# Attended values kept by channel and divided by denominators from products with ones

## What was changed

The 16 heads are laid out so that two heads fill a strip of 32 partitions. `V` holds per pair of heads 64 columns: the even head's 16 values, 32 zeros, the odd head's 16 values. The first 32 columns place the even head in the strip's upper half, the last 32 the odd head in its lower half, and the two products accumulate. The attended values of a sequence then take 256 columns of `o_bank` (two chunks of 128 channels), and eight more products with `ones_half` put the denominators of the same channels in the other 256 columns. VectorE takes the reciprocal of those and multiplies straight into `ON`, which is now by channel and double-buffered. The copy into `OE`, its transposes and the transposes of `ON` are gone; ScalarE and VectorE split `ON` for the output projection from SBUF. The order of rows of `Wo` follows. The order of steps on each of the four compute engines, and of the first loads, is written anew.

```diff
 def unit_order():
-    return np.array([(8 * (i // 2) + 2 * j + i % 2) * DK + e
-                     for j in range(NBANK) for i in range(4) for e in range(DK)])
+    return np.array([(8 * (r // 2) + 2 * (2 * c + r % 2) + odd) * DK + e
+                     for c in range(DC) for r in range(4) for odd in range(2) for e in range(DK)])
...
-        V = sb("V", [P, 2, GB, H, 2 * DK])
+        V = sb("V", [P, 2, GB, H // 2, 4 * DK])
+        ones_half = sb("ones_half", [P, 4 * DK])
-        OE = sb("OE", [P, 512])
-        recip = sb("recip", [P, H])
-        ON = sb("ON", [P, GB, D])
+        recip = sb("recip", [P, DC * SEQ])
+        ON = sb("ON", [P, 2, DC, GT])
...
# SyncE: the loads of la_row, lb_row, la_raw now stand ahead of the four bias loads,
# those of the second group's context and x and of wi_raw behind the bias loads
...
# GpSimd, once
-            nc.gpsimd.memset(V[:, :, :, :, :], 1.0).then_inc(const_ready, 1)
+            nc.gpsimd.memset(V[:, :, :, :, :], 0.0).then_inc(const_ready, 1)
+            nc.gpsimd.memset(ones_half[:, 0:DK], 1.0).then_inc(const_ready, 1)
+            nc.gpsimd.memset(ones_half[:, DK:3 * DK], 0.0).then_inc(const_ready, 1)
+            nc.gpsimd.memset(ones_half[:, 3 * DK:4 * DK], 1.0).then_inc(const_ready, 1)
...
# ScalarE
-            def attended(group, b):
-                ...
-                act.activation(OE[:, :], o_bank[:, :], ACT.Copy).then_inc(oe_done, 1)
             def attention_high(group):
-                act.wait_ge(ot_done, g + 1)
+                act.wait_ge(on_done, 2 * g + 2)
-                act.activation(OS[0][:, :, :], chain_bank(g)[:, :].rearrange("p (c t) -> p c t", c=DC),
-                               ACT.Copy).then_inc(o_hi, 1)
+                act.activation(OS[0][:, :, :], ON[:, par, :, :], ACT.Copy).then_inc(o_hi, 1)
...
# VectorE
             def normalise(group, b):
-                dve.wait_ge(tok_done, 2 * g + b + 1)
-                by_head = o_bank[:, :].rearrange("p (h e) -> p h e", e=2 * DK)
-                nc.vector.reciprocal(recip[:, :], by_head[:, :, DK]).then_inc(recip_done, 1)
+                dve.wait_ge(av_done, 2 * g + b + 1)
+                nc.vector.reciprocal(recip[:, :], o_bank[:, DC * SEQ:2 * DC * SEQ]).then_inc(recip_done, 1)
                 dve.wait_ge(recip_done, 2 * g + b + 1)
-                nc.vector.tensor_tensor(ON[:, b, :].rearrange("p (h e) -> p h e", e=DK), by_head[:, :, 0:DK],
-                                        recip[:, :].unsqueeze(2).broadcast_to([P, H, DK]), ALU.mult
-                                        ).then_inc(on_done, 1)
+                nc.vector.tensor_tensor(ON[:, par, :, b * SEQ:(b + 1) * SEQ],
+                                        o_bank[:, 0:DC * SEQ].rearrange("p (c q) -> p c q", q=SEQ),
+                                        recip[:, :].rearrange("p (c q) -> p c q", q=SEQ), ALU.mult).then_inc(on_done, 1)
             def values(group):
                 nc.vector.tensor_copy(
-                    V[:, par, :, :, 0:DK].rearrange("p b h e -> p (b h) e"),
-                    i_bank[1][:, :].rearrange("p (a e) -> p a e", e=DK)).then_inc(v_evac, 1)
+                    V[:, par, :, :, :].rearrange("p b m (s e) -> p (b m) s e", e=DK)[:, :, 0:4:3, :],
+                    i_bank[1][:, :].rearrange("p (m o e) -> p m o e", o=2, e=DK)).then_inc(v_evac, 1)
...
# TensorE
             def attend(group, b):
-                for j in range(NBANK):
-                    for i in range(4):
-                        head = 8 * (i // 2) + 2 * j + i % 2
-                        last = nc.tensor.matmul(o_bank[32 * i:32 * i + 32, j * SEQ:(j + 1) * SEQ],
-                                                V[:, par, b, head, :], PT[:, j, i * SEQ:(i + 1) * SEQ],
-                                                start=True, stop=True)
+                for c in range(DC):
+                    for odd in range(2):
+                        for r in range(4):
+                            j, i = 2 * c + r % 2, 2 * (r // 2) + odd
+                            nc.tensor.matmul(o_bank[32 * r:32 * r + 32, c * SEQ:(c + 1) * SEQ],
+                                             V[:, par, b, 4 * (r // 2) + j, 2 * DK * odd:2 * DK * (odd + 1)],
+                                             PT[:, j, i * SEQ:(i + 1) * SEQ], start=(odd == 0), stop=(odd == 1),
+                                             skip_group_check=True)
+                for odd in range(2):
+                    for r in range(4):
+                        i = 2 * (r // 2) + odd
+                        last = nc.tensor.matmul(o_bank[32 * r:32 * r + 32, DC * SEQ:2 * DC * SEQ],
+                                                ones_half[:, 2 * DK * odd:2 * DK * (odd + 1)],
+                                                PT[:, r % 2:NBANK:2, i * SEQ:(i + 1) * SEQ], start=(odd == 0),
+                                                stop=(odd == 1), skip_group_check=True)
                 last.then_inc(av_done, 1)
-            def attended_by_token(group, b):
-                ...
-            def attention_transposed(group):
-                ...
```

More of the change, by code:

```diff
@@ L338, in _ @@
                              ).then_inc(setup_la, 16)
+            sp.wait_ge(bias_stored, 16)
+            for c in range(DC):
+                for odd in range(2):
+                    src = bass.AP(bias_scratch.tensor, (8 * c + odd) * 2 * SEQ,
+                                  [[1, SEQ], [4 * SEQ, 4], [1, SEQ]])
+                    sp.dma_start(bias[:, :, 2 * c + odd, :], src).then_inc(bias_ready, 16)
+            sp.wait_ge(mask_stored, 16)
+            load_mask(0, 0)
+            sp.dma_start(CT[:, 1, :, :], ctx_v[1]).then_inc(ctx_loaded[1], 16)
+            sp.dma_start(XL[:, 1, :, :], xt_v[1]).then_inc(xt_loaded[1], 16)
+            sp.dma_start(wi_raw[:, :, :], wi_t.rearrange("(c p) f -> p c f", p=P)).then_inc(setup_wi, 16)
+            sp.dma_start(XS[:, 1, :, :], x_v[1]).then_inc(x_loaded[1], 16)
             for e in range(TOPK):
@@ L485, in step @@
                     lower(near[0], 0, 0)
+                    lower(near[0], 0, 1)
+                if near[-2]:
+                    hidden_low(near[-2], 0)
                 if near[1]:
                     query_input_low(near[1])
[L488 to L491, removed]
+                if near[-2]:
+                    hidden_low(near[-2], 1)
+                    hidden_low(near[-2], 2)
+                    hidden_low(near[-2], 3)
                 if near[0]:
@@ L507, in step @@
                     lower(near[0], 1, 3)
+                if near[-1]:
+                    second_deviation(near[-1])
+                if near[1]:
+                    first_deviation(near[1])
                 if near[2]:
@@ L525, in prologue @@
                 lower(whole[0], 1, 3)
-                first_deviation(whole[1])
+                pool.wait_ge(sub_done, 8)
+                expert_step_low(0)
+                pool.wait_ge(step_split, 3)
                 context_low(whole[2])
+                query_input_low(whole[2])
                 lower(whole[1], 0, 0)
@@ L574, in prologue @@
                 lower(whole[3], 1, 3)
+                first_deviation(whole[4])
+                second_deviation(whole[2])
                 context_low(whole[5])
@@ L654, in keys_high @@
                     act.wait_ge(k_done, g + 1)
+                    if isinstance(g, int) and g == 0:
+                        act.wait_ge(setup_gates, 96)
                     if from_group(g, 1):
@@ L762, in step @@
                     hidden_high(near[-2], 1)
+                if near[-1]:
+                    attention_high(near[-1])
+                if near[-2]:
                     relu_first(near[-2], 3)
@@ L778, in step @@
                     queries_high(near[1])
-                if near[-1]:
-                    attention_high(near[-1])
+                    keys_high(near[1], 1)
                 if near[0]:
@@ L783, in step @@
                     exps(near[0], 1, 1)
-                    attended(near[0], 0)
                     exps(near[0], 1, 2)
@@ L796, in step @@
                     relu_first(near[-1], 0)
-                if near[0]:
-                    attended(near[0], 1)
+                    relu_first(near[-1], 1)
+                    relu_second(near[-1], 0)
+                    relu_second(near[-1], 1)
             def weights_high(n, loaded, done):
@@ L836, in prologue @@
                 queries_high(whole[0])
+                context_high(whole[1])
                 query_input_high(whole[1])
+                gate_tanh()
                 exps(whole[0], 0, 0)
-                context_high(whole[1])
+                signed_experts()
                 keys_high(whole[1], 0)
+                output_weights_high()
+                exps(whole[0], 0, 1)
+                queries_high(whole[1])
                 keys_high(whole[1], 1)
-                queries_high(whole[1])
+                expert_step_high()
                 query_input_high(whole[2])
```

(203 more changed lines are left out.)

437 lines of the change are left out of this document (169 added, 268 removed).

## The program it belongs to

```python
# 64 sequences of 128 tokens, 256 channels, 16 heads of 16; all float32
q = (layernorm(x) @ Wq.T).reshape(B, 128, 16, 16)
k = (ctx @ Wk.T).reshape(B, 128, 16, 16)
v = (ctx @ Wv.T).reshape(B, 128, 16, 16)
scores = einsum('bqhd,bkhd->bhqk', q, k) + bias          # bias by relative position
scores = where(mask, scores, -1e9)
attn = softmax(scores, axis=-1)
out = einsum('bhqk,bkhd->bqhd', attn, v).reshape(B, 128, 256)
x = x + tanh(g_xattn) * (out @ Wo.T)
h = layernorm(x)
# two experts that share wi, wo and have adapters (A, Bm) of their own:
x = x + tanh(g_ffn) * sum(top_k_values[e] * (relu(h @ wi.T + (h @ A[e].T) @ Bm[e].T) @ wo.T) for e in (0, 1))
```

## Baseline

| | |
|---|---|
| time, median of 3 (lowest to highest) | 975.92 us (975.72 to 977.69) |
| profiled execution: its own time / its span | 976.37 us / 974.6 us |
| TensorE products busy | 945.6 us, 97% of the span |
| TensorE weight loads busy (overlap products) | 885.5 us, 91% |
| VectorE busy | 729.5 us, 75% |
| ScalarE busy | 559.4 us, 57% |
| GpSimd busy | 572.2 us, 59% |
| chain of work that ended last | TensorE 94%, DMA 1%, GpSimd 1%, VectorE 1% |
| DMA, mean | 53 GB/s |

### One profiled run, no edit

How to read it: one execution, slowest core, us unless ns; L and a number is a source line. 1 busy time by engine, 2 the same in 40 slices (tenths; PEclk the granted TensorE clock), 3 DMA queues, 4 the chain that set the end, 5 groups by cost and what they waited for, 6 DMA issues and landing times.

```text
span 974.6 us, 27939 instructions
## 1 busy us (share of the span) xinstructions
PE 945.6 (97%) x10458; PEld 885.5 (91%) x10458; DVE 729.5 (75%) x1444; ACT 559.4 (57%) x1004; POOL 572.2 (59%) x593
## 2 busy tenths in 40 slices
PE   4989999999999999999999999999999999999998
PEld 3579999999999999999999999999999999999998
DVE  3898787777787777787777777777777777787763
ACT  2465665556565556565556566555566555565554
POOL 3477665556665556665556665556765555765444
PEclk8899999999999999999999999999999999999999
DMA  7421112101211101111101111101112111200000
GB/s 216 127 67 50 61 50 62 55 19 61 60 48 59 54 18 57 59 48 59 55 22 52 59 48 59 58 29 42 59 48 59 59 33 37 72 6 24 23 23 23
DMA packets 54704, 51.71 MB, mean 53 GB/s; under 512 B 4978, under 2 KB 54258, under 8 KB 54658
## 3 DMA queue, kind: packets, MB, share of 16 engines
q1 hardware_dynamic: 53794, 51.08, 16.9%
q10 hardware_dynamic: 864, 0.00, 0.0%
HBM read 42.63 MB, written 8.44 MB: 52 GB/s over the span
## 4 chain that ended last, share of the span: by engine, by line
PE 94%; DMA 1%; POOL 1%; issue 1%; DVE 1%; SPq 1%; ACT 0%; ACTq 0%; DVEq 0%; POOLq 0%
PE i L1765 18%; PE y L1791 18%; PE s L1680 11%; PE o L1695 6%; PE s L1662 5%; PE i L1577 4%; PE i L1587 4%; PE y L1587 4%; PE y L1577 4%; PE y L1596 4%; PE i L1779 4%; PE y L1736 3%; PE s L1655 3%; PE o L1704 3%; POOL T L465 1%
## 5 line engine op out<-in xcount | busy, mean ns | idle before, releaser
L465 POOL TENSOR_TENSOR T<-T,top 128x512 f32<-128x512 f32 x256 | 268.5, 1051 | 154.7 <-DVE top L1079 151.9
L677 ACT ACTIVATE PT<-s 128x512 f32<-128x512 f32 x256 | 146.9, 600 | 109.0 <-PE s L1680 106.3
L472 POOL TENSOR_TENSOR H_lo<-hf,H_hi 128x512 fp32r<-128x512 f32 x128 | 164.3, 1296 | 58.6 <-ACT H_hi L733 58.4
L1070 DVE SCALAR_TENSOR_TENSOR T<-s,rstd,bias 128x512 f32<-128x512 f32 x256 | 187.6, 744 | 5.7 <-PE s L1662 4.5
L1079 DVE TENSOR_REDUCE top<-T 128x4 f32<-128x512 f32 x256 | 173.1, 678 | 1.0
L1680 PE MATMUL s<-ident,T 128*128 128x128 f32 x1024 | 143.5, 273 | 2.0 <-POOL T L465 1.4
L1765 PE MATMUL i<-XT_lo,wi_hi 128*128 128x256 f32 x500 | 145.1, 290 | 0.0
L1791 PE MATMUL y<-wf_hi,H_lo 128*128 128x256 f32 x496 | 141.0, 284 | 0.0
L1765 PE MATMUL i<-XT_hi,wi_hi 128*128 128x256 f32 x500 | 139.6, 279 | 0.0
L1765 PE MATMUL i<-XT_hi,wi_lo 128*128 128x256 f32 x500 | 139.6, 279 | 0.0
L1791 PE MATMUL y<-wf_hi,H_hi 128*128 128x256 f32 x496 | 138.4, 279 | 0.0
(11 more groups left out here) (183 smaller groups left out, 2302.1 us busy)
## 6 DMA issues: line engine op xcount, KB each, us to landing
CT<-ctx_t SPq DMA_DIRECT2D x32, 256.0 KB, 2.8
XL<-x_t SPq DMA_DIRECT2D x32, 256.0 KB, 2.7
XS<-x SPq DMA_DIRECT2D x32, 256.0 KB, 3.0
X<-x SPq DMA_DIRECT2D x32, 256.0 KB, 3.5
out<-X SPq DMA_DIRECT2D x32, 256.0 KB, 2.2
MB<-mask_scratch SPq DMA_DIRECT2D x32, 128.0 KB, 2.9
bias<-bias_scratch SPq DMA_DIRECT2D x4, 256.0 KB, 4.7
wi_raw<-wi_t SPq DMA_DIRECT2D x1, 1024.0 KB, 8.7
```

The lines of the kernel that those rows point to most:

```text
L465: nc.gpsimd.tensor_tensor(T[:, b, j, :, :], T[:, b, j, :, :], top[:, b, j, :].unsqueeze(2).broadcast_to([P, 4, SEQ]), ALU.subtract).then_i ...
L472: nc.gpsimd.tensor_tensor(HS[1][:, 2 * n:2 * n + 2, :], hf[:, n % 2, :].rearrange("p (f t) -> p f t", f=2), HS[0][:, 2 * n:2 * n + 2, :].b ...
L677: act.activation(PT[:, j, :], s_bank[j][:, :], ACT.Exp).then_inc(exp_done, 1)
L1070: nc.vector.scalar_tensor_tensor(out=T[:, b, j, :, :].rearrange("p i k -> p (i k)"), in0=s_bank[j][:, :], scalar=rstd1[:, par, b:b + 1], i ...
```

## Measured

The kernel now needs 6.5% more time.

The changed kernel takes 1039.62 us (median; 1039.5 to 1040.39) against 975.82 us for the kernel before in the same comparison: ratio 1.0649, 95% interval 1.0631 to 1.0667. It is 63.8 us slower.

A forecast was written before the change was run, and what follows sets the result against it. The prediction took TensorE to bound the kernel, busy 318.64 of 320 us between 180 and 500 us. It summed 976 + 13.6 (TensorE's net) - 5 (both ends) to about 984 us, 8 in 10 between 969 and 995 us.

The forecast's parts named there:

- TensorE's net is +13.6 us: On TensorE, 256 OE and 124 ON transposes (together 57.8 us) go and 256 quartets of products with ones (about 71 us) come.
- Records in four strips might cost by number and not by width: Rival on TensorE: 1024 new records at 33.8 ns take 34.6 us, kernel near 948 us; any faster outcome had 0.20.
- Both ends of the kernel give back 5 us: Start and end: adapter loads go ahead of bias loads, the last group loses a copy and two transpose rounds; 5 us allowed.
- The reciprocal grows to between 1 and 1.8 us: On VectorE, from 16 to 256 elements a partition; 249 ns becomes a guessed 1 to 1.8 us, some 50 to 100 us in all.
- tighter, but mostly hidden: VectorE, raised to about 80 to 85% of the span, was expected to stay mostly hidden; the sum has no term for it.

## Afterwards

### Why the prediction was wrong

The forecast was 984 us, from 969 to 995, slower; the direction was right and the size was not. Its steps, one by one:

- *TensorE's net is +13.6 us: 57.8 us of transposes removed, 71 us of products with ones added.* About right. With the reciprocal cut to 16 of its 256 columns, so that nothing in the steady stretch waited for it, TensorE's busy time was 960.6 us, 15.0 us over the 945.6 us of before. The closeness is partly luck. The rows count the modelled tail of each record, which overlaps the next product: four transposes of the attended values show as 0.60 us, but the next product starts 0.46 us after the first of them (515.03 and 515.49 us in the kernel before); the products with ones of one sequence show as 1.05 us and take 0.97 (505.12 to 506.09 us with the short reciprocal). By these spacings, as an estimate, 96 sets of four transposes took 44 us and 64 passes of products with ones take 62 us, +18 us. Both terms were too large, and most of that cancelled.
- *Records in four strips might cost by number and not by width, 34.6 us in all.* This rival falls. The 1024 records of 256 columns took 67.0 us, 262 ns for four abreast, while the 2048 of 128 columns still took 69.2 us, 135 ns for four. Four abreast, the time went nearly by the columns.
- *Both ends of the kernel give back 5 us.* The size came out, the place did not. With the short reciprocal TensorE's idle time was 23.0 us (983.6 - 960.6) against 29.0 us before. But the first 40 us gave only 0.5 of these 6.0 us (15.4 us idle against 15.9), and the stretch behind 940 us gave nothing (4.2 against 4.0). Between 40 and 180 us it was 1.7 us, and between 180 and 940 us 4.0 (0.2 us idle against 4.2).
- *The reciprocal grows to between 1 and 1.8 us, 50 to 100 us more of VectorE, which then is busy for 80 to 85% of the span.* Right: 1752 ns, 96 us more for the reciprocal, 80% of the span.
- *VectorE gets "tighter, but mostly hidden", so its longer reciprocal adds nothing to the sum.* This is the step that failed: the length of the reciprocal cost 55.0 us. VectorE's spare share of 15 to 20% was taken as a sign that TensorE wouldn't feel its instructions. TensorE feels when an instruction ends, and a spare share doesn't say that.

The main cause of the 63.8 us is the long reciprocal at the places where it stands in the engines' fixed orders. Cut to 16 columns, with all else kept, the kernel took 984.6 us, 55.0 us less. One step of the loop (two sequences) took 31.22 us in the changed kernel, 29.47 with the short reciprocal and 29.13 on average in the kernel before. The 8.8 us that stay over the kernel before (984.6 - 975.82) are near the 8.6 us that the forecast had for TensorE's products and the two ends; as said, that sum is right in part by luck. Kept long, but with the division moved behind the steps that TensorE waits for and one ScalarE step moved behind two others, it took 994.23 us, 45.4 us less; which of the two moves did how much was not tried. Either the cut or the moves cure most of the loss, so the two effects are not to be added: it takes the length and the place together. In the changed kernel the result is two waits of TensorE per loop step, in all 22.3 us for a relu behind a step of ScalarE that waited for the division and 17.8 us for a residual behind the division on VectorE.

VectorE's load is not the cause: with the moved steps VectorE was busy for 271.83 of 320 us of the steady stretch, more than in the changed kernel (261.63), and TensorE for 319.70. Nor is the new layout of the orders, apart from this one instruction. The old order didn't suit it either: the same long reciprocal, put into the kernel before with its result unused, cost 49.9 us, there through a PSUM bank that the next sequence's products waited for (31.0 us in 31 waits).

One part stays open. TensorE's busy time is 8.7 us higher in the changed kernel (969.3) than with the short reciprocal (960.6), on the same instructions. Ends of products are modelled, and after a wait some products show longer (the transposes behind the residual 286 ns each against 274); that the waits make these 8.7 us is argued and not shown.

### What to carry to other kernels

Where one engine is busy for all of a stretch, cost a grown instruction on another by what stands behind it in that engine's order and who awaits that, and not by the engine's spare share. A wait is named after the last step in a chain: follow the timeline back from "waits for the relu" to what held up the queue ahead of the relu. When an instruction gets seven times longer, lay the order out anew with its measured length, or make it act on fewer elements; with 16 columns nothing in the steady stretch waited for it.

### What the runs showed of the hardware

Of VectorE's wide instructions the reciprocal was the dearest by the element: 251 ns for 16 columns and 1752 ns for 256, so (1752 - 251)/240 = 6.25 ns for each further element of a partition. An operation on two tensors took 424 ns for 256 columns (the multiplication) and 687 ns for 512 (the residual, with the short reciprocal), about 1.03 ns for each further one. No other VectorE instruction of 256 or more columns in the run with the short reciprocal took over 2.2 ns an element, its fixed part included. The Trainium skill, "VectorE: DVE Perf Modes", section "First, the fixed hardware budget", says that the reciprocal runs as a hardware divide in iterations with a repeat count of 8. It gives no duration. Read as eight cycles for an element, which is our reading, and with the clock of 0.96 GHz that the same page of the Trainium skill states, an estimate would be 251 + 240 x 8.33 = 2250 ns. The 1752 ns measured here are less, and they decide.
